# Joined loads as gates for weights and first tap, and a one-step Softplus for the second group

### What does this kernel compute?

```python
xz = x @ W_in
x_inner, z = jnp.split(xz, 2, axis=-1)
x_conv = lax.conv_general_dilated(x_inner, conv_w, window_strides=(1,), padding=[((K - 1) // 2, K // 2)],
                                  dimension_numbers=('NWC', 'WIO', 'NWC')) + conv_b
x_conv = silu(x_conv)
BC = x_conv @ W_x
Bm, Cm = jnp.split(BC, 2, axis=-1)
delta = jax.nn.softplus(x_conv @ W_dt + b_dt)
A = -jnp.exp(A_log)

def step(h, inp):
    x_t, d_t, B_t, C_t = inp
    A_disc = jnp.exp(d_t[:, :, None] * A)
    h = A_disc * h + (d_t * x_t)[:, :, None] * B_t[:, None, :]
    y_t = jnp.einsum('bds,bs->bd', h, C_t)
    return (h, y_t)
...
y = jnp.swapaxes(ys, 0, 1) + D * x_conv
y = y * silu(z)
out = y @ W_out
```

### What was edited?

`wi` is issued when `in0` has landed, and `tap1` when `in1` has; as one queue issues in order, all later loads follow behind them, and `raw2` now stands ahead of `dtx`. For the second group delta is one Softplus activation for each of the three chunks, read from PSUM; the clamp, Exp, Ln and the maximum are left out for this group, and ScalarE loads the table of Softplus ahead of it and that of Exp again behind it. The lists of the four engines are laid anew. The diff is cut: of the lists, the entries near the front and near the second group's delta are shown; further moves of the later entries, of the same kind, are left out.

```diff
@@ -38,7 +38,8 @@
 POS_SIDE = 32
 ROUND = 12582912.0
 SP_MAX = 40.0
-EXP_LN, SILU = "natural_log_exp_and_others", "silu_and_others"
+EXP_LN, SILU, SOFTPLUS = "natural_log_exp_and_others", "silu_and_others", "softplus"
+DIRECT = (1,)
 
 GROUPS = ((0, 6), (6, 10))
 TILES = ((0, 0, 6), (1, 6, 5), (1, 11, 5))
...
-SP_ORDER = ['in0', 'in1', 'wi', 'tap1', 'tap2', 'tap0', 'tap3', 'x1', 'dtx', 'raw2', 'raw1', 'wo', 'rows']
+WAIT_AHEAD = {"wi": "in0", "tap1": "in1"}
+SP_ORDER = ['in0', 'in1', 'wi', 'tap1', 'tap2', 'tap0', 'tap3', 'x1', 'raw2', 'dtx', 'raw1', 'wo', 'rows']
 PE_BEFORE = {
-    0: [("warm", 3, 0, 7), ("dterm", 0, 0, 7), ("warm", 6, 0, 1), ("emb", 0, 0, 3), ("warm", 4, 0, 1), ("emb", 0, 1, 3),
-        ("warm", 8, 0, 1), ("turnx", 0, 0, 3), ("xin", 0, 0, 5), ("z", 0, 0, 0), ("conv", 0, 0, 2),
-        ("conv", 0, 1, 2), ("conv", 0, 2, 2), ("conv", 0, 3, 1), ("conv", 0, 4, 1), ("conv", 0, 5, 1),
-        ("conv", 0, 6, 2), ("conv", 0, 7, 1), ("conv", 0, 8, 3), ("conv", 0, 9, 3), ("conv", 0, 10, 3),
-        ("w", 0, 0, 0)],
-    1: [("w", 1, 0, 0), ("conv", 0, 11, 3), ("emb", 1, 0, 1), ("dt", 0, 0, 2), ("emb", 2, 0, 4),
-        ("turnx", 1, 0, 1), ("dt", 0, 1, 5)],
-    2: [("w", 2, 0, 0), ("dt", 0, 2, 3), ("turnx", 2, 0, 4), ("bc", 0, 0, 6), ("xin", 1, 0, 4),
-        ("selB", 0, 0, 2), ("selB", 0, 1, 5), ("selB", 0, 2, 3), ("selC", 0, 0, 6), ("conv", 1, 0, 1),
-        ("conv", 1, 1, 1)],
...
-    6: [("w", 6, 0, 6), ("conv", 1, 11, 1), ("z", 1, 0, 4)],
-    7: [("w", 7, 0, 2), ("dt", 1, 0, 1)],
-    8: [("w", 8, 0, 0), ("selB", 0, 3, 5), ("sum", 0, 0, 7)],
-    9: [("w", 9, 0, 2), ("bc", 1, 0, 6), ("bT", 1, 0, 3), ("sum", 1, 0, 7), ("sum", 2, 0, 7), ("turnu", 1, 0, 2)],
-    10: [("w", 10, 0, 3), ("turnu", 2, 0, 1), ("bT", 2, 0, 4)],
...
+    0: [("warm", 10, 0, 0), ("emb", 0, 0, 2), ("emb", 0, 1, 2), ("warm", 8, 0, 6), ("turnx", 0, 0, 5),
+        ("xin", 0, 0, 5), ("z", 0, 0, 1), ("conv", 0, 0, 4), ("conv", 0, 1, 4), ("conv", 0, 2, 4),
+        ("conv", 0, 3, 3), ("conv", 0, 4, 3), ("conv", 0, 5, 3), ("conv", 0, 6, 4), ("conv", 0, 7, 3),
+        ("conv", 0, 8, 5), ("conv", 0, 9, 5), ("conv", 0, 10, 5), ("conv", 0, 11, 5), ("emb", 1, 0, 4),
+        ("dt", 0, 0, 3), ("emb", 2, 0, 6), ("dt", 0, 1, 1), ("dterm", 0, 0, 7), ("dt", 0, 2, 5),
+        ("turnx", 1, 0, 0), ("turnx", 2, 0, 2), ("bc", 0, 0, 4), ("xin", 1, 0, 0), ("selB", 0, 0, 2),
+        ("w", 0, 0, 1), ("selC", 0, 0, 4), ("selB", 0, 1, 6), ("selB", 0, 2, 5)],
+    1: [("w", 1, 0, 4)],
+    2: [("w", 2, 0, 1), ("conv", 1, 0, 0)],
...
+    7: [("w", 7, 0, 3), ("conv", 1, 9, 0), ("conv", 1, 10, 0)],
+    8: [("w", 8, 0, 6), ("conv", 1, 11, 0), ("z", 1, 0, 1)],
+    9: [("w", 9, 0, 0), ("dt", 1, 0, 2), ("bT", 1, 0, 6), ("bc", 1, 0, 4), ("selB", 0, 3, 3), ("sum", 0, 0, 7)],
+    10: [("w", 10, 0, 2), ("turnu", 1, 0, 1), ("sum", 1, 0, 7), ("sum", 2, 0, 7)],
+    11: [("w", 11, 0, 1)],
...
 DVE_BEFORE = {
-    0: [("first_moments", 0), ("normalise", 0), ("clamp_delta", 0, 0), ("first_moments", 1),
-        ("make_delta", 0, 0), ("normalise", 1), ("first_moments", 2), ("clamp_delta", 0, 1), ("normalise", 2),
-        ("make_delta", 0, 1), ("clamp_delta", 0, 2), ("split_bc", 0), ("make_delta", 0, 2), ("d_term", 0)],
-    9: [("clamp_delta", 1, 0)],
-    10: [("split_bc", 1), ("make_delta", 1, 0)],
-    12: [("weight_scales", 0)],
-    15: [("scan_out", 0)],
-    17: [("out_moments", 0), ("d_term", 1)],
-    18: [("out_normal", 0)],
-    22: [("weight_clip", 0)],
...
+    0: [("first_moments", 0), ("normalise", 0), ("first_moments", 1), ("clamp_delta", 0, 0), ("normalise", 1),
+        ("make_delta", 0, 0), ("first_moments", 2), ("clamp_delta", 0, 1), ("normalise", 2),
+        ("make_delta", 0, 1), ("clamp_delta", 0, 2), ("d_term", 0), ("split_bc", 0), ("make_delta", 0, 2)],
+    9: [("make_delta", 1, 0), ("split_bc", 1)],
+    13: [("weight_scales", 0)],
+    14: [("scan_out", 0)],
+    15: [("out_moments", 0)],
+    16: [("d_term", 1)],
+    17: [("out_normal", 0)],
...
 ACT_BEFORE = {
     0: [("keep_embedding", 0), ("normal_T", 0), ("x_inner", 0), ("conv_silu", 0, 0), ("conv_silu", 0, 1),
-        ("z_silu", 0), ("conv_silu", 0, 2), ("softplus", 0, 0), ("keep_embedding", 1), ("weight_sums", 0)],
-    1: [("keep_embedding", 2), ("normal_T", 1), ("softplus", 0, 1), ("normal_T", 2), ("softplus", 0, 2)],
-    2: [("x_inner", 1), ("weight_sums", 1)],
-    3: [("keep_c", 0, 0)],
-    9: [("conv_silu", 1, 0), ("weight_sums", 2), ("z_silu", 1)],
-    11: [("softplus", 1, 0)],
-    12: [("keep_b", 1)],
-    13: [("keep_uT", 1)],
-    20: [("keep_b", 2), ("keep_uT", 2)],
+        ("conv_silu", 0, 2), ("z_silu", 0), ("softplus", 0, 0), ("keep_embedding", 1), ("weight_sums", 0)],
+    1: [("keep_embedding", 2), ("softplus", 0, 1), ("normal_T", 1), ("normal_T", 2), ("softplus", 0, 2),
+        ("weight_sums", 1), ("x_inner", 1), ("keep_c", 0, 0)],
+    10: [("conv_silu", 1, 0), ("z_silu", 1), ("weight_sums", 2), ("softplus", 1, 0), ("keep_b", 1)],
+    11: [("keep_uT", 1)],
+    15: [("keep_b", 2)],
+    20: [("keep_uT", 2)],
...
@@ -204,14 +202,13 @@ POOL_BEFORE
     0: [("root_x", 0), ("root_x", 1), ("root_x", 2)],
     4: [("add_beta", 0)],
     7: [("add_beta", 1)],
-    9: [("add_beta", 2)],
-    10: [("widen_b", 1)],
-    16: [("root_a", 0)],
...
+    9: [("widen_b", 1)],
+    15: [("root_a", 0)],
+    17: [("widen_b", 2)],
...
@@ -430,6 +427,8 @@
                      "rows": (row[:], rows.to_broadcast([P, ROWS])),
                      **{f"tap{k}": (flat(cw[:, k]), conv_w[k]) for k in range(TAPS)}}
             for name in SP_ORDER:
+                if name in WAIT_AHEAD:
+                    q.wait_ge(S[f"{WAIT_AHEAD[name]}_loaded"], 16)
                 q.dma_start(*loads[name]).then_inc(S[f"{name}_loaded"], 16)
             for g in range(NG):
                 q.wait_ge(S["c_kept"], g + 1)
@@ -573,7 +572,17 @@
                                           bias=vec[:, V_CB + m:V_CB + m + 1])
                 last.then_inc(free("conv", g, part), 1)
 
+            def softplus_direct(g, part):
+                functions(SOFTPLUS)
+                b = ready(act, "dt", g, part)
+                for j, m in enumerate(PARTS[g][part]):
+                    last = act.activation(dlt[:, m, COLS[g]], bank(b, N[g], P, j * N[g]), ACT.Softplus,
+                                          bias=vec[:, V_BDT + m:V_BDT + m + 1])
+                last.then_inc(S["sp_ready"], 1)
+
             def softplus(g, part):
+                if g in DIRECT:
+                    return softplus_direct(g, part)
                 functions(EXP_LN)
                 act.wait_ge(S["dtc_ready"], parts_before(g, part) + 1)
                 s = spl[:, span(g, part), COLS[g]]
@@ -604,7 +613,8 @@
                 s0, ns = SG[TILES_OF[g][0]][i]
                 n = len(TILES_OF[g])
                 if i == 0 and c in [p[0] for p in PARTS[g]]:
-                    act.wait_ge(S["delta_ready"], parts_before(g, [p[0] for p in PARTS[g]].index(c)) + 1)
+                    act.wait_ge(S["sp_ready" if g in DIRECT else "delta_ready"],
+                                parts_before(g, [p[0] for p in PARTS[g]].index(c)) + 1)
                 src = dlt[:, c, COLS[g]].rearrange("p (k b t) -> p k b t", k=n, t=T)[:, :, :, 1:T]
                 for s in range(s0, s0 + ns):
                     to = dec[g][:, c, :, s, :].rearrange("p k (b t) -> p k b t", t=T)[:, :, :, 1:T]
@@ -721,12 +731,13 @@
             def make_delta(g, part):
                 b, n = PLAN["dt", g, part][0], parts_before(g, part) + 1
                 dve.wait_ge(S["sp_ready"], n)
-                for j, m in enumerate(PARTS[g][part]):
-                    last = dve.scalar_tensor_tensor(dlt[:, m, COLS[g]], bank(b, N[g], P, j * N[g]),
-                                                    vec[:, V_BDT + m:V_BDT + m + 1], spl[:, m, COLS[g]], ALU.add,
-                                                    ALU.max)
-                last.then_inc(S["delta_ready"], 1)
-                dve.wait_ge(S["delta_ready"], n)
+                if g not in DIRECT:
+                    for j, m in enumerate(PARTS[g][part]):
+                        last = dve.scalar_tensor_tensor(dlt[:, m, COLS[g]], bank(b, N[g], P, j * N[g]),
+                                                        vec[:, V_BDT + m:V_BDT + m + 1], spl[:, m, COLS[g]], ALU.add,
+                                                        ALU.max)
+                    last.then_inc(S["delta_ready"], 1)
+                    dve.wait_ge(S["delta_ready"], n)
                 freed(dve, "conv", g, part)
                 c = span(g, part)
                 dve.tensor_tensor(u[:, c, COLS[g]], dlt[:, c, COLS[g]], xc[:, c, COLS[g]], ALU.mult).then_inc(
```

More of the change, by code:

```diff
@@ L112, in left_after_pairs @@
     return ns - ns // 2 if (t, i) in PAIRED else ns
-SP_ORDER = ['in0', 'in1', 'wi', 'tap1', 'tap2', 'tap0', 'tap3', 'x1', 'dtx', 'raw2', 'raw1', 'wo', 'rows']
+WAIT_AHEAD = {"wi": "in0", "tap1": "in1"}
```

(79 more changed lines are left out.)

### What does the profiler show before the change?

One profiled execution on the slowest core, in us unless ns is written; L12 is line 12 of the kernel. 1 busy time (PEld: TensorE's weight loads), 2 busy tenths in 40 slices (PEclk: granted clock), 3 DMA queues, 4 the chain that ended last, 5 costly groups with the idle time before them and its releaser, 6 DMA issues.

```text
span 109.9 us, 1921 instructions; the slowest of 8 cores (107.3 to 109.9 us)
## 1 busy us (share of the span) xinstructions
PE 98.5 (90%) x611; PEld 80.8 (74%) x611; DVE 73.0 (66%) x153; ACT 64.1 (58%) x166; POOL 59.5 (54%) x84
## 2 busy tenths in 40 slices
PE   5984989999999999999999999978999697897980
PEld 5973779998869999997776566833775297875960
DVE  0000300000468989998999979999999998889980
ACT  4001134035497999999989999999090200257750
POOL 6200200000230079999999799839999994256900
PEclk9999999999999999999999999999999999999996
DMA  1999999996000240000009800000000000000002
GB/s 31 253 255 276 343 330 329 324 320 256 14 0 8 75 157 0 3 6 0 2 28 212 259 14 0 0 0 0 6 0 0 0 0 0 3 0 6 0 5 71
DMA packets 2692, 9.85 MB, mean 90 GB/s; under 512 B 377, under 2 KB 667, under 8 KB 2555
## 3 DMA queue, kind: packets, MB, share of 16 engines
q1 hardware_dynamic: 2656, 9.70, 29.3%
q10 hardware_dynamic: 27, 0.03, 0.1%
HBM read 9.50 MB, written 0.23 MB: 89 GB/s over the span
## 4 chain that ended last, share of the span: by engine, by line
PE 51%; POOL 17%; ACT 8%; DMA 8%; issue 7%; DVE 6%; SPq 0%; POOLq 0%; DVEq 0%
PE ps L1011 16%; POOL rings L494 10%; PE ps L1078 8%; DMA head<-first 8%; ACT dec L611 6%; PE ps L986 6%; PE ps L965 5%; PE ps L946 4%; PE ps L1023 3%; POOL sm L468 2%; POOL rings L500 2%; PE ps L1034 1%; PE ps L968 1%; POOL cw L508 1%; POOL sm L467 1%
## 5 line engine op out<-in xcount | busy, mean ns | idle before, releaser
L494 POOL TENSOR_TENSOR rings<-rings,Cs 128x408 f32<-128x408 f32 (+2 forms) x30 | 32.6, 1101 | 9.3 <-ACT Cs L586 6.6
L796 DVE TENSOR_TENSOR_SCAN rings<-dec,ps 128x408 f32<-128x408 f32 (+2 forms) x30 | 30.9, 1052 | 1.2 <-ACT dec L611 0.6
L611 ACT ACTIVATE dec<-dlt,A 128x96 f32<-128x96 f32 (+1 forms) x96 | 29.0, 390 | 0.2 <-ACT cw L591 0.2
L1078 PE MATMUL ps<-rings,ident 128*128 128x255 f32 (+3 forms) x88 | 19.5, 371 | 1.4 <-POOL rings L494 1.4
L467 POOL TENSOR_SCALAR sm<-sm 85x1 f32<-85x1 f32 (+1 forms) x12 | 3.0, 249 | 31.7 <-DVE sm L702 31.5
L1078 PEld LDWEIGHTS ps<-rings,ident 128*128 128x128 f32 x88 | 15.1, 189 | 6.2 <-issue 3.8
L1011 PE MATMUL ps<-xinT,cw 128*128 128x96 f32 (+5 forms) x144 | 18.2, 287 | 0.0
L1011 PEld LDWEIGHTS ps<-xinT,cw 128*128 128x128 f32 x144 | 17.9, 191 | 0.1
L1108 PE MATMUL ps<-cw 85*128 85x425 f32 (+1 forms) x36 | 15.3, 550 | 0.8 <-issue 0.8
L946 PE MATMUL ps<-ones 128*128 128x128 f32 x94 | 13.8, 305 | 1.1 <-DVE ones L688 1.1
L946 PEld LDWEIGHTS ps<-ones 128*128 128x128 f32 x94 | 13.2, 218 | 1.7 <-DVE ones L688 1.1
(11 more groups left out here) (112 smaller groups left out, 129.6 us busy)
## 6 DMA issues: line engine op xcount, KB each, us to landing
cw<-conv_w SPq DMA_DIRECT2D x4, 576.0 KB, 12.6
Cs<-c_rows SPq DMA_DIRECT2D x2, 680.0 KB, 7.3
raw<-f_in SPq DMA_DIRECT2D x1, 1024.0 KB, 19.1
wdx<-w_dtx SPq DMA_DIRECT2D x1, 720.0 KB, 15.6
Cs<-c_rows SPq DMA_DIRECT2D x1, 612.0 KB, 4.9
wi<-w_in SPq DMA_DIRECT2D x1, 576.0 KB, 10.7
row<-rows SPq DMA_DIRECT2D x1, 544.0 KB, 20.4
xp<-x SPq DMA_DIRECT2D x1, 510.0 KB, 14.7
```

Of the source, the lines that this page charges most:

```text
L494: product = pool.tensor_tensor(h, h, flat(Cs[t][:, s0:s0 + ns, :]), ALU.mult)
L611: last = act.activation(to, src, ACT.Exp, scale=A[:, c, s:s + 1])
L796: dve.tensor_tensor_scan(ring[k % RING][:, 0:n], flat(dec[g][:, c, TILES_OF[g].index(t), s0:s0 + ns, :]), w, 0.0, ALU.mult, ALU.add).then_ ...
L1078: last = pe.matmul(bank(b, nc_ * M[t], P, cs[0] * M[t]), ident[:], h[:, :, r * M[t]:(r + 1) * M[t]], start=False, stop=(end and r == left ...
```

### What were the times without the change?

| what | before |
|---|---|
| time, median of 3 (lowest to highest) | 112.06 us (111.98 to 112.45) |
| time of the profiled execution | 111.59 us |
| span of its slowest core; of all cores | 109.9 us; 107.3 to 109.9 us |
| busy TensorE, VectorE, ScalarE, GpSimd | 98.5, 73.0, 64.1, 59.5 us |
| table loads of ScalarE | 6 of 1.283 us |
| chain that ended last: TensorE, GpSimd, ScalarE, loads, VectorE | 51%, 17%, 8%, 8%, 6% |

### What did the forecast say?

Bound in turn by loads, TensorE and, from about 31 us, a handover among ScalarE's decays, VectorE's scans and GpSimd's weighing. 112.06 - 2.0 + 1.3 - 1.3 = 110.06, told as 110.0 us, range 108.0 to 112.4.

### Faster or slower?

New time over old: 1.0174, so slower.

| what | before | after |
|---|---|---|
| time, median (lowest to highest) | 112.02 us (110.69 to 112.45), 4 executions | 113.47 us (112.66 to 115.73), 4 executions |
| ratio to before, 95% interval | | 1.0174 (1.0109 to 1.0239): longer, the interval lies above 1 and reaches across 1.02 |
| time of the profiled execution | 111.59 us | 113.71 us |
| span of its slowest core; of all cores | 109.9; 107.3 to 109.9 us | 111.8; 106.7 to 111.8 us |
| first convolution ends, by core | 22.52 to 25.14 us | 22.69 to 27.80 us |

A forecast was written before the change was run, and what follows sets the result against it.

The forecast's parts named there:

- The first load: Front: with 0.98 MB of first loads alone through at about 6.3 us, the first products gain some 3.4 us.
- The queue's pause: Front: while the queue refills, an estimated 1.5 us, putting the last tap at 17.5; convolution starts near 15, waiting a little.
- the gain of the front: From first load to first convolution: convolution starts near 15 us instead of 17.11, counted as 2.0 us gained.
- The middle: Second group's delta and scans: decays keep 0.7 of the front's 2.0 us; lighter VectorE and new order give back about 1.3.
- The prediction's way to slower: Longer load pause holds the convolution 1 us beyond 17.1, extra table load stays on the chain: 114.3 us; slower given 0.16.

### Why was the prediction wrong?

The main cause of the 1.7% is the wait ahead of the first tap, placed behind the wait ahead of the in-projection's weights. With the tap's wait alone taken out, the ratio to the kernel before fell from 1.0174 to 0.997 (0.992 to 1.002), the median from 113.47 to 112.00 us. That wait makes the load queue pause; the taps then land after TensorE is ready for them, TensorE stops inside the first convolution, and on some cores its granted clock falls from 1.00 to 0.50 behind the stop. On the slowest core of the profiled execution the wait took 1.28 us, and the 66 matmuls behind it 10.81 us instead of 7.36 at the pace of before. That the tap's wait by itself costs time is not shown: with the wait ahead of the in-projection's weights taken out instead, the one execution that can be compared took 112.04 us.

Step by step, as the prediction had it:

- *The first load, no longer sharing its bandwidth, lands 3.4 us sooner.* Right in direction, too large. It landed at 7.2 to 7.7 us on the eight cores, not at 6.3. TensorE's second embedding half began at 9.68 us on the slowest core before and at 7.45 on the slowest core after: 2.2 us. And the gain was only there where sharing had hurt: the second half began at 6.98 on core 7 before, and at 7.58 after.
- *The queue's pause is 1.5 us, so the last tap lands at 17.5, and as it is needed only six products after the start, the convolution hardly waits.* This is the step that failed. No row stood behind the 1.5 us; by the rates, 3.93 MB were through at about 18.0 us after, 2.0 us later than before. The larger error is the count itself, which takes the taps to be in once the bytes up to them are through. Loads behind the taps were in flight with them, and on the slowest core before the last tap landed at 18.2 us, not at 16.0; after the change it landed at 20.6 on the slowest core. And the last tap was not the one that held the convolution. The convolution starts at 14.88 us on that core, needs its second tap 0.7 us later and its third a product later, and these landed at 16.95 and 18.4 us. Other cores started on the third tap at 17.94 and 18.43.
- *What a wait costs is its own length.* Nowhere said, but the sum rests on it, and it is the larger miss: behind 1.28 us of waiting the clock was at half for nearly 7 us, and the 66 matmuls behind the wait took 3.45 us longer. Not all of that is the clock's. By the landings of the taps, an unbroken clock would have waited for the third tap to 18.4 and, with ten products of 0.67 us, ended the convolution at about 25.1 us (an estimate from these rows), where the slowest core before ended at 25.14. By this estimate the late taps alone eat the gain of the front, and the fallen clock adds the 2.7 us from there to 27.80. With 14 matmuls on ones put ahead of the convolution no core waited, the clock held there on every core, each convolution took 8.17 us, and its latest end was 26.42 us, although the filler itself took 3.15 us; the time did not gain by it, 113.40 us, as what follows grew to more than 85 us on five cores. The Trainium skill, page "TensorE: Matmul & The Clock Gate", section "HAM oscillation — how this bites in real kernels", describes matmuls that wait for the next load and start the following stretch at half rate; the trace agrees, with 29 matmuls in 6 us behind the wait and 38 in 4 us once the clock was back, though the waits of that example, about 3 to 5 us, are longer than the 1.28 us here.
- *All cores behave like the slowest one.* Also unsaid: the sum took one core's rows. Before, the convolution ended at 22.52 to 25.14 us by core; after, at 22.69 to 27.80. Five of the eight spans are shorter than before; the time is that of the worst of eight, and the gates widened that spread from 2.6 to 5.1 us.
- *The middle gives nothing: one more table load on ScalarE, 0.7 us of the front's 2.0 kept, 1.3 us given back by a lighter VectorE.* Net zero was forecast from the convolution's end on; it came out 0.76 us better on the slowest core. The three Softplus activations cost 0.99 us, less than the 1.24 us of Exp and Ln. The load of its table hid behind TensorE's product; that of Exp behind it had nothing to hide in and took its 1.28 us, and so did that of Silu ahead of it, which the old order had behind TensorE's convolution (45.39 to 46.67 us, with the convolution done at 46.63). Counted from the convolution's end, VectorE's last scan was through 1.2 us sooner (84.19 + 3.82 - 25.14 = 62.87 us before, 86.56 + 2.89 - 27.80 = 61.65 after), and the tail behind it took 0.45 us longer. How much of the 0.7 is Softplus and how much the new orders was not tried.

The prediction's way to slower, taps that hold the convolution 1 us beyond 17.1 us and a table load that stays whole, 114.3 us in all, was half of what happened: late taps, yes, but inside a convolution that started at 14.88; the table load was paid for by the rest, and the clock took its place. That 114.3 lies near the 113.47 measured is luck.

The two waits put into the old kernel by themselves gave the same picture, 113.33 us with waits for taps and a clock of 0.57 behind them on the slowest core. Both waits taken out of the new kernel, with four filler matmuls put back between the halves of the first embedding, gave ratio 0.997 (0.991 to 1.003). So Softplus, table load and new orders are not the loss.

What stays open: why the same length of wait lets the clock fall on one core and not on another. Behind 1.28 us it fell, behind 0.93 us not, and with the wait of the in-projection's weights alone one core waited 2.07 us and kept 1.00. The first of these waits came after six matmuls of the convolution, the other two after twelve; but with the taps' wait alone one core waited 0.36 us after six and 1.21 us after twelve and kept 1.00 too.

### What carries over to other kernels?

Before a load is held back to speed up the one ahead of it, write down for every later load when its first reader is ready, on the core where it lands last; here the first reader of the second tap came 0.7 us behind the first. With many loads in flight, take each load's landing from the trace instead of adding up bytes in order of issue: the sum gave 16.0 us for the last tap, its row 18.2. A wait that is moved from a place with filler to one without can cost more than its length, so see what TensorE does in the microseconds before and behind it, and give it work there. When a time is the slowest core's, read the step in question on every core: a change can leave most cores as they were and lose it all on one.

### What did the runs show of the hardware that I had not expected?

- A wait on the queue's own landed loads can nearly empty it: with the wait ahead of the first tap alone, one core's transfers ran at 55 GB/s from 8 to 11 us, between stretches of 232 and 270. The Trainium skill, "DMA: Bandwidth & Descriptors", section "Anatomy of one DMA — SWDGE (gpsimd) path", puts about 2 us of fixed cost on a transfer whatever its size, for another issue path than this one; the smallest transfers that this queue made here, 5.3 KB, took 1.4 us from issue to landing in the median on six of the eight cores and 4.0 us on the other two, so this trace shows a somewhat smaller cost at best.
- In the profiled execution after, one core of each neighbouring pair was late (0, 3, 5 and 6 got their first half at 5.91 to 6.27 us) and the other early (1, 2, 4 and 7 at 4.23 to 4.61). Convolution ends of 27.80 and 22.69 us stand beside each other on cores 5 and 4. Which core leads changes between kernels; that a gate stretches such a lead, as the core with the earlier landing issues sooner, and that the pair shares something, is argued, not shown.
- A new table on ScalarE cost 1.283 us each time, and no gap was seen behind it: on the slowest core after, the load at 49.15 us was followed by an activation at 50.44.
- In the profiled executions each fall of the clock in the first 30 us came behind waits for loads; after the change it stayed at half for 3.4 us of matmuls on one core and 6.8 on another.
